# A Mamba block with feed-forward: the product of the earlier tokens' states in one instruction per group in place of two

**Profile.** One profiled execution on the slowest core, in us unless ns is written; L12 is line 12 of the kernel. 1 busy time (PEld: TensorE's weight loads), 2 busy tenths in 40 slices (PEclk: granted clock), 3 DMA queues, 4 the chain that ended last, 5 costly groups with the idle time before them and its releaser, 6 DMA issues.

```text
span 191.7 us, 2232 instructions; the slowest of 8 cores (184.8 to 191.7 us)
## 1 busy us (share of the span) xinstructions
PE 177.3 (92%) x674; PEld 74.0 (39%) x674; DVE 142.3 (74%) x251; ACT 115.6 (60%) x164; POOL 129.5 (68%) x136
## 2 busy tenths in 40 slices
PE   7769999998999989988997999599999999998994
PEld 2323344443334433212132221074464445446593
DVE  2487998930999957997977779999569999924400
ACT  2505437756999899655855777969193555400660
POOL 4079887897899909999999920299637999800000
PEclk9969969888888888888888888757888888888888
DMA  4993049930099700029930000000000000000001
GB/s 77 182 291 122 14 93 305 340 143 0 14 209 366 302 2 3 0 23 312 419 125 0 0 0 0 3 0 0 0 2 2 2 0 0 3 0 0 0 0 55
DMA packets 8868, 16.33 MB, mean 85 GB/s; under 512 B 1268, under 2 KB 5112, under 8 KB 8856
## 3 DMA queue, kind: packets, MB, share of 16 engines
q1 hardware_dynamic: 8856, 16.19, 27.9%
HBM read 15.79 MB, written 0.39 MB: 84 GB/s over the span
## 4 chain that ended last, share of the span: by engine, by line
PE 76%; DVE 7%; ACT 6%; issue 4%; DMA 4%; SPq 1%; DVEq 0%
PE stage_ps L1154 18%; PE ab_ps L1030 11%; PE da_ps L1115 6%; PE stage_ps L1058 5%; PE stage_ps L1131 4%; PE stage_ps L1030 4%; DMA front_a<-in_convw_t 4%; PE ab_ps L1058 4%; DVE front_b L795 3%; PE ab_ps L1161 2%; PE da_ps L1313 2%; DVE front_a L795 2%; PE stage_ps L1152 1%; PE ab_ps L1115 1%; ACT da_ps L526 1%
## 5 line engine op out<-in xcount | busy, mean ns | idle before, releaser
L444 POOL TENSOR_TENSOR own_d<-dtu,own_d 128x512 f32<-128x512 f32 x32 | 39.6, 1299 | 4.8 <-DVE part L782 4.8
L432 POOL TENSOR_TENSOR own_d<-dtu,brep 128x512 f32<-128x512 f32 x28 | 34.6, 1274 | 4.3 <-DMA brep<-bc_scratch 2.6
L526 ACT ACTIVATE da_ps<-log_odd,cols 128x512 f32<-128x512 f32 x32 | 21.5, 685 | 10.5 <-DVE xn L824 4.2
L782 DVE CUSTOM_DVE_ANT_0 da_ps<-da_ps,own_d 128x512 f32<-128x512 f32 x30 | 20.3, 711 | 9.4 <-ACT da_ps L506 9.2
L514 ACT ACTIVATE xn<-da_ps 128x1024 f32<-128x1024 f32 x22 | 21.9, 1021 | 6.8 <-PE ab_ps L1115 3.6
L1115 PE MATMUL da_ps<-diag_a,dt_pair 32*128 32x512 f32 x96 | 24.6, 751 | 0.6 <-DVE part L782 0.6
L506 ACT ACTIVATE da_ps<-dt_first,cols 128x512 f32<-128x512 f32 x32 | 20.8, 681 | 6.1 <-DVE dt_first L750 3.6
L1030 PE MATMUL ab_ps<-h_all,wconv 128*128 128x512 f32 x40 | 21.8, 702 | 1.6 <-DVE wconv L942 1.6
L455 POOL TENSOR_TENSOR xn<-xn,brep 128x512 f32<-128x512 f32 x10 | 12.4, 1267 | 14.2 <-DVE xn L824 14.2
L795 DVE TENSOR_TENSOR front_a<-xn,stage_ps 128x1024 f32<-128x1024 f32 x11 | 13.2, 1219 | 3.5 <-PE stage_ps L1093 1.7
L1030 PEld LDWEIGHTS ab_ps<-h_all,wconv 128*128 128x128 f32 x40 | 9.0, 231 | 13.8 <-issue 13.8
(11 more groups left out here) (230 smaller groups left out, 324.9 us busy)
## 6 DMA issues: line engine op xcount, KB each, us to landing
brep<-bc_scratch SPq DMA_DIRECT2D x15, 512.0 KB, 9.0
own_d<-bc_scratch SPq DMA_DIRECT2D x8, 512.0 KB, 9.9
front_a<-in_x SPq DMA_DIRECT2D x2, 256.0 KB, 5.1
front_a<-in_convw_t SPq DMA_DIRECT2D x1, 512.0 KB, 7.2
x_late<-in_x SPq DMA_DIRECT2D x2, 256.0 KB, 8.7
w<-in_w_t SPq DMA_DIRECT2D x2, 256.0 KB
brep<-bc_scratch SPq DMA_DIRECT2D x2, 256.0 KB, 5.9
win<-in_win_t SPq DMA_DIRECT2D x1, 256.0 KB, 5.5
```

The lines of the kernel that those rows point to most:

```text
L432: pool.tensor_tensor(drive[:, i % RING, :], dtu[0][:, half, :], brep[:, n, :], ALU.mult).then_inc(S["drive_pool"], 1)
L444: pool.tensor_tensor(own_d[:, i, :], dtu[OWN][:, half, :], own_d[:, NSTATE + n, :], ALU.mult).then_inc(S["own_drive"], 1)
L526: act.activation(own_decay_place(i), dt_own[:, half, :], ACT.Exp, scale=a_c[:, i:i + 1]).then_inc(S["own_da"], 1)
```

**Old kernel.**

- time, median of 3: 192.37 us (192.24 to 192.47)
- profiled execution, its own time: 193.47 us
- its span, slowest core (all cores): 191.7 us (184.8 to 191.7)
- granted TensorE clock, by core: 0.815 to 0.846
- TensorE busy: 177.3 us, 92%
- VectorE busy: 142.3 us, 74%
- GpSimd busy: 129.5 us, 68%
- ScalarE busy: 115.6 us, 60%
- the 32 half products (L795): first starts at 72.0 us, last at 120.7 us

**Task.**

```python
dt = softplus(u @ W_dt.T + b_dt)
dA = exp(dt[..., None] * A)                      # A = -exp(A_log)
dBu = dt[..., None] * Bmat[:, :, None, :] * u[..., None]

def step(s, inp):
    dA_t, dBu_t, C_t = inp
    s = dA_t * s + dBu_t
    y_t = jnp.einsum('bdn,bn->bd', s, C_t)
    return (s, y_t)
```

**Patch.** The exponentials of a group go into one of two places of four banks' width (2048 columns), in place of one of three places of 1024 columns; a step's exponential waits until the product of two groups before is done. VectorE makes one product of 2048 columns per group, when both exponentials are there. The buffers `x_late` and `h_all` become one, which gives the second wide place and two more places to the ring of scanned states (16 in place of 14). The second of the two bundles of front work for chunk 1 stands ahead of group 2 in place of between its halves.

```diff
-E_RING = 3
-S_RING = 14
+E_RING = 2
+S_RING = 16
...
-        x_late = sb("x_late", [P, 2, CH])
+        late = sb("late", [P, 2 * CH + NCH * (HALO + CH)])
         x_in = [v.rearrange("p (t d) -> p t d", t=TT)
-                for v in (front_a[:, 0, :], front_a[:, 1, :], x_late[:, 0, :], x_late[:, 1, :])]
+                for v in (front_a[:, 0, :], front_a[:, 1, :], late[:, CH:2 * CH], late[:, 0:CH])]
...
-        h_rows = h_all[:, 0:2 * CH].rearrange("p (a t) -> p a t", a=2)
-        e_places = (xn_rows[:, 0:2, :], xn_rows[:, 2:4, :], h_rows)
+        late_rows = late[:, CH:5 * CH].rearrange("p (a t) -> p a t", a=4)
+        e_places = (xn_rows, late_rows)
...
                 act.wait_ge(S["step_mm"], q + 1)
-                if q >= E_RING:
-                    act.wait_ge(S["x_done"], q - E_RING + 1)
-                act.activation(e_places[q % E_RING], step_banks[step_slot(q)], ACT.Exp).then_inc(S["e_done"], 1)
+                g, pr = divmod(q, HALF)
+                if g >= E_RING:
+                    act.wait_ge(S["x_done"], g - E_RING + 1)
+                act.activation(e_places[g % E_RING][:, 2 * pr:2 * pr + 2, :], step_banks[step_slot(q)], ACT.Exp).then_inc(S["e_done"], 1)
...
-            def step(q):
-
-                half, c, blk, pr = step_parts(q)
-                dve.wait_ge(S["d_load"], q // LOAD_STEPS + 1)
-                dve.wait_ge(S["e_done"], q + 1)
-                g = q // HALF
+            def step_group(g):
+
+                half, c, blk = GROUPS[g]
+                dve.wait_ge(S["d_load"], HALF * g // LOAD_STEPS + 1)
+                dve.wait_ge(S["e_done"], HALF * (g + 1))
                 if g >= 2:
                     dve.wait_ge(S["o_sums"], g - 1)
...
-                dve.tensor_tensor(x_places[g % 2][:, 2 * pr:2 * pr + 2, :].rearrange("p j (n d) -> p j n d", n=NSTATE),
-                                  e_places[q % E_RING].rearrange("p j (n d) -> p j n d", n=NSTATE),
-                                  d.unsqueeze(2).to_broadcast([P, 2, NSTATE, STRIP]), ALU.mult).then_inc(S["x_done"], 1)
+                d = bank_y[:, blk * P:(blk + 1) * P].rearrange("p (j d) -> p j d", j=STRIPS)
+                dve.tensor_tensor(x_places[g % 2].rearrange("p j (n d) -> p j n d", n=NSTATE),
+                                  e_places[g % E_RING].rearrange("p j (n d) -> p j n d", n=NSTATE),
+                                  d.unsqueeze(2).to_broadcast([P, STRIPS, NSTATE, STRIP]), ALU.mult
+                                  ).then_inc(S["x_done"], 1)
...
-                if q in (2, 5):
+                if q in (2, 4):
                     front_dt(1, q // 4)
                     front_dtu(1, q // 4)
                     suffix_sums(1, q // 4)
...
             for q in range(STEPS):
                 beside_steps(q)
-                step(q)
+                if q % HALF == HALF - 1:
+                    step_group(q // HALF)
```

More of the change, by code:

```diff
@@ L132, in adaln_mamba_ffn @@
         shift1 = sb("shift1", [P, NCH, TT])
-        h_all = sb("h_all", [P, NCH * (HALO + CH)])
-        h_t = h_all[:].rearrange("p (c t) -> p c t", c=NCH)
+        h_t = late[:, 2 * CH:].rearrange("p (c t) -> p c t", c=NCH)
         log_odd = sb("log_odd", [P, HALF, CH])
@@ L159, in adaln_mamba_ffn @@
         xn_rows = xn[:].rearrange("p c t d -> p c (t d)")
-        h_rows = h_all[:, 0:2 * CH].rearrange("p (a t) -> p a t", a=2)
-        e_places = (xn_rows[:, 0:2, :], xn_rows[:, 2:4, :], h_rows)
+        late_rows = late[:, CH:5 * CH].rearrange("p (a t) -> p a t", a=4)
+        e_places = (xn_rows, late_rows)
         x_places = (front_a[:], front_b[:])
-        s_places = [v[:, k, :] for v, n in ((xn_rows, 4), (h_rows, 2), (front_a, 4), (front_b, 4)) for k in range(n)]
+        s_places = [v[:, k, :] for v, n in ((xn_rows, 4), (late_rows, 4), (front_a, 4), (front_b, 4)) for k in range(n)]
         yg = dt_first[:, :, 0:CH]
@@ L783, in reduce_tile @@
                                          ).then_inc(S["part_done"], 1)
-            def step(q):
-                half, c, blk, pr = step_parts(q)
-                dve.wait_ge(S["d_load"], q // LOAD_STEPS + 1)
-                dve.wait_ge(S["e_done"], q + 1)
-                g = q // HALF
+            def step_group(g):
+                half, c, blk = GROUPS[g]
+                dve.wait_ge(S["d_load"], HALF * g // LOAD_STEPS + 1)
+                dve.wait_ge(S["e_done"], HALF * (g + 1))
                 if g >= 2:
                     dve.wait_ge(S["o_sums"], g - 1)
-                pair = slice(blk * P + pr * 2 * STRIP, blk * P + (pr + 1) * 2 * STRIP)
-                d = bank_y[:, pair].rearrange("p (j d) -> p j d", j=2)
-                dve.tensor_tensor(x_places[g % 2][:, 2 * pr:2 * pr + 2, :].rearrange("p j (n d) -> p j n d", n=NSTATE),
-                                  e_places[q % E_RING].rearrange("p j (n d) -> p j n d", n=NSTATE),
-                                  d.unsqueeze(2).to_broadcast([P, 2, NSTATE, STRIP]), ALU.mult).then_inc(S["x_done"], 1)
+                d = bank_y[:, blk * P:(blk + 1) * P].rearrange("p (j d) -> p j d", j=STRIPS)
[3 more added lines that the diff above has]
+                                  ).then_inc(S["x_done"], 1)
             def carry_states(half):
@@ L818, in scan @@
                 if i == 0:
-                    dve.wait_ge(S["x_done"], STEPS)
+                    dve.wait_ge(S["x_done"], len(GROUPS))
                 if i >= S_RING:
                     dve.wait_ge(S["sum_done"], i - S_RING + 1)
-                elif i >= 6:
-                    dve.wait_ge(S["o_sums"], len(GROUPS) - (i < 10))
+                elif i >= 8:
+                    dve.wait_ge(S["o_sums"], len(GROUPS) - (i < 12))
                 dve.tensor_tensor_scan(to, da, own_d[:, i, :], carry[:, i:i + 1], ALU.mult, ALU.add
@@ L1090, in load_d @@
                 else:
-                    pe.wait_ge(S["x_done"], k * LOAD_STEPS)
+                    pe.wait_ge(S["x_done"], k * LOAD_STEPS // HALF)
                 for t in range(TT):
@@ L1126, in sum_group @@
                     pe.wait_ge(S["carry_done"], 1)
-                pe.wait_ge(S["x_done"], HALF * (g + 1))
+                pe.wait_ge(S["x_done"], g + 1)
                 x_group = x_places[g % 2].rearrange("p j (n d) -> p n j d", n=NSTATE)
@@ L1148, in y_sum @@
                         pe.wait_ge(S["diag_r"], 1)
-                        pe.wait_ge(S["x_done"], STEPS)
+                        pe.wait_ge(S["x_done"], len(GROUPS))
                     else:
```

**Outcome.** The edit cost 1.3% of the run time.

| | before | after |
|---|---|---|
| time, median of 4 runs each | 192.31 us (191.68 to 192.47) | 194.32 us (194.16 to 194.69) |
| ratio to before | | 1.013, 95% interval 1.0086 to 1.0173 |
| profiled execution, its own time | 193.47 us | 194.69 us |
| its span, slowest core (all cores) | 191.7 us (184.8 to 191.7) | 192.9 us (187.9 to 192.9) |
| granted TensorE clock, by core | 0.815 to 0.846 | 0.818 to 0.842 |

The changed kernel is 2.0 us slower by the medians (1.7 to 3.3 us by the interval of the ratio), although VectorE has 1.0 us less to do. The forecast was 194.8 us.

A forecast was written before the change was run, and what follows sets the result against it. From 72 to 122 us TensorE, VectorE and ScalarE turn round each other; later TensorE is gapless, passing delay to the end. 192.4 + 1.0 (start) + 1.7 (loads) - 0.3 (ScalarE) gave 194.8 us, between 193.0 and 196.2.

The forecast's parts named there:

- The stretches behind a load of d: After each of three loads of d, the whole product ends later than two halves: about 0.55 us each, together 1.7.
- The start of the stage: First groups: VectorE starts after the second exponential at 74.1 us, so product 3 ends at 88.6, not 87.6: 1.0 us later.
- What ScalarE gives back: At the stage's end ScalarE, done earlier than the sums, copies the last of them sooner: 0.3 us off.
- The sum: Whole kernel: 192.4 + 1.0 + 1.7 = 195.1 us, less 0.3, giving the predicted 194.8 us.
- The way it would have been faster: Exponentials run ahead of the products, leaving only the saving per group, 16 times: about 190.5 us; chance of faster 0.11.
- The saving of 0.12 us: VectorE's products: one fixed instruction cost removed per group, some 0.12 us, 16 times.
- the forecast's own 2.35 and 2.3 us: VectorE's product: the pair of halves takes 2.35 us, one product of 2048 columns was put at 2.3.

**Why the prediction was right.**

The main cause of the measured 2.0 us is the wait that the single product brings: it can start only when both exponentials of its group are there, where the first half used to start on one. With the product cut in two and each half on its own wait, all else of the change kept, the kernel took 192.77 us, against 193.14 us for the one before in the same session; with both halves made to wait for both exponentials it took 195.7 us. By the times of TensorE's own instructions this wait costs 3.70 us from the first load of d to the last sum, and the wide instruction gives 0.70 us of it back.

- **The stretches behind a load of d.** The forecast was 0.55 us for each of three. The whole product was to start when the second exponential ends and run 2.3 us from there. Measured: 11.39 us in place of 10.75, 13.46 in place of 12.82, and 11.39 in place of 10.75, each 0.64 us. The missing 0.09 us is the step from the end of the exponential to the start of the product (121.67 + 1.94 = 123.61, start 123.70), which the forecast left out. The last exponential itself kept its place, 8.96 us behind the start of the load (111.24 to 120.20 before, 114.65 to 123.61 after), as the forecast had it. The largest wait is not at the last product, where the forecast read the loss, but at the second behind the load, where everything restarts one after the other: 1.02 us there, then 0.19 and 0.18. From the second product on the starts follow TensorE's pace of some 2.48 us per group (118.75, 121.23, 123.70).
- **The start of the stage.** The forecast was +1.0 us, measured was +0.58 (22.49 against 21.91 from the first load to the second). The order of the work was right; the term was mis-sized because it added up durations. VectorE ran its six pieces in 14.01 us (74.50 to 88.51) and not in 4 x 2.3 + 2 x 2.66 = 14.52, as each instruction overlaps the one before by nearly 0.1 us; the 0.1 us from the end of the second exponential to the first product (74.39, 74.50), which the forecast left out, took a little of that back. The new order of the front work is a small gain in this (0.29 us when moved alone).
- **What ScalarE gives back.** The forecast was 0.3 us. From the last sum's first matmul to the first sum of the own tokens took 6.1 us before on the one core with an undisturbed clock and 5.7 us after on the five such cores: 0.4 us. Before, ScalarE was still at its own decays when the sum ended; after, it is done with them by then and copies the sums at once, 1.33 us behind that first matmul in place of 1.75.
- **The sum.** The forecast was 1.0 + 1.7 - 0.3 = 2.4 us; measured terms give 0.58 + 3 x 0.64 - 0.4 = 2.1 us, and the time moved by 2.0. The misses, 0.4 us too much at the start and 0.3 too little behind the loads, partly cancelled, which is luck. The last 0.1 us proves nothing: the interval of the measured difference goes from 1.7 to 3.3 us, and the slowest core also holds falls of the clock of 1.2 to 2.3 us (below) that the sum leaves out.
- **The way it would have been faster** was that exponentials run ahead of the products and leave only the saving of the wide instruction, put at 0.12 us per group. They don't: in the changed kernel, ahead of its exponentials from 74 us on, ScalarE waited 14.0 us for TensorE and 2.6 us for VectorE. A wait for a place does occur once (2.56 us ahead of group 4's exponentials, until product 2 is done), and with two wide places but split products on their own waits the load behind it came no later than before (21.55 us from load to load, against 21.91). The saving of 0.12 us was put too high as well, and against the forecast's own 2.35 and 2.3 us: a pair of halves lasts 2.35 us and one product 2.29, so it is 0.06 us per group.

Two products of 1220 and 2284 ns for 1024 and 2048 columns, taken as a straight line, give 1.04 ns a column and 156 ns that an instruction costs whatever its width. The Trainium skill, VectorE: DVE Perf Modes, section "The TRN2 errata — SBUF-src ops pay a fixed extra latency per instruction", states a fixed cost per instruction and a measured fixed term of about 150 cycles, which at the 0.96 GHz it gives is 156 ns: the trace agrees, though the page measured operands in SBUF and one of the two here is read from PSUM. But the starts in the trace show that some of it is hidden under the instruction before: 2.24 us from start to start for a pair of halves with work behind it (77.71 to 79.95, with each half on its own wait), 2.18 for the whole.

The Trainium skill, Perfetto Trace Analysis, section "Optimizing Scalar/DVE Operations", gives about 60 ns of busy time per instruction of VectorE on SBUF, about 125 ns on PSUM, says that the profiled latency is about twice that because part of it overlaps with the next instruction, and goes on: "Grouping and performing larger operations can improve throughput if the engine is saturated." The 0.06 us saved per group agrees with the figure for SBUF, although one operand lies in PSUM; the overlap of nearly 0.1 us makes the fixed part in the durations (156 ns) about 2.6 times the saved one, where the page has about twice. The condition was not met here: with the halves on their own waits VectorE already stood idle for 6.5 us in front of its products. Grouping made the stage 3.0 us longer (58.73 against 55.73 us), though with the waits made equal the grouped product was the better by 0.70 us.

**What to carry to other kernels.**

Before two instructions become one, ask when the second input of the pair is ready: the merged instruction starts on the later one, and in a chain that restarts at a barrier that delay is paid at each restart. Here it cost 3.70 us over the start and three reloads of d, while the fixed cost saved was 0.06 us a time. When a row of work on one engine is added up, take starts from the trace and not durations. To compare two kernels whose cores start a stage at different times, measure between marks inside the stage.

**What the runs showed of the hardware.**

TensorE's granted clock falls from 0.81 to 0.50, of full speed (2.4 GHz) the lower level of 1.2 GHz, for some us around the end of the stage on many cores, but not on all. Windows of core 0 before, TensorE alone; columns: window, its us, busy us (instructions), clock, DMA share, GB/s:

```profile
120.00:122.00 2.00, 0.78 (x10) 0.81 0.03 8
122.00:123.00 1.00, 1.00 (x8) 0.81 0.00 0
123.00:124.00 1.00, 0.26 (x4) 0.81 0.00 0
124.00:125.00 1.00, 0.63 (x3) 0.52 0.00 0
125.00:126.00 1.00, 1.00 (x8) 0.50 0.00 0
...
130.00:132.00 2.00, 2.00 (x4) 0.67 0.00 0
```

Windows of core 4 after, the same place in its own stage; columns as before, with TensorE, weight loads, VectorE, ScalarE and GpSimd:

```profile
124.00:126.00 2.00, 0.83 (x8) 0.00 (x0) 1.99 (x1) 2.00 (x5) 0.00 (x0) 0.81 0.03 8
126.00:127.00 1.00, 0.96 (x8) 0.17 (x8) 0.88 (x1) 1.00 (x3) 0.00 (x0) 0.81 0.00 0
127.00:128.00 1.00, 0.30 (x4) 0.00 (x0) 1.00 (x2) 0.84 (x3) 0.45 (x1) 0.81 0.00 0
128.00:129.00 1.00, 0.98 (x8) 0.98 (x9) 1.00 (x2) 0.94 (x2) 1.00 (x2) 0.81 0.00 0
129.00:130.00 1.00, 1.00 (x7) 0.88 (x7) 1.00 (x2) 0.52 (x2) 1.00 (x1) 0.81 0.00 0
```

TensorE was idle to nearly the same degree ahead of both (0.78 and 0.83 us busy of 2, then 1.00 and 0.96 of 1, then 0.26 and 0.30 of 1), yet the clock fell on one and not on the other. The fall makes the way from the last sum to the first own sum up to 2.3 us longer (6.1 us on the undisturbed core before, up to 8.4). In the profiled executions the mean clock at this place was below 0.81 on seven of eight cores before and three of eight after. That is why the two spans differ by only 1.2 us (191.7 and 192.9) while the undisturbed path differs by 2.1: the slowest core before had a fall there, 8.4 us in place of 6.1, and the slowest after had none there, but one that cost 1.2 us at 89 to 93 us (12.62 in place of 11.39 between its loads). With the product in halves the clock fell there on seven cores when each half had its own wait and on five when both waited for both exponentials; with the front work moved alone, on seven. Whether the change itself makes the fall rarer, one profiled execution of each does not tell.

The Trainium skill, TensorE: Matmul & The Clock Gate, section "What's actually happening", says that the clock is half rate by default and that activity releases it. The trace agrees as to the level, 0.50 behind 4 us in which TensorE was busy for 2.0 (core 0 before); core 4 after kept 0.81 behind 2.1 us of 4.
